# The cumulated-sum stage with tile 0 brought forward and the last output tile spread over later tiles

## The edit

Tile 0: the weights are split per projection n (three pieces) and not per block of rows; the first high part stands ahead of the exponentials of unit 62, its low part behind the codes of output tile 6, and tile 0 is transposed and split (turn(0), turned_low(0)) within the attention's last units; the other two pieces follow it. Output tile 6's last steps move from the attention into tile 0 of the stage. Output tile 7 is rounded in tiles 1 to 3 (two of its steps on ScalarE), transposed at the end of tile 3, projected at the end of tile 4, through the bank ps_t and not ps_y, and added in tile 5; the layer norms of tiles 6 and 7 are now made apart, in tiles 1 and 5. cumulate is cut in two: the sum of w stays behind the second projection and waits for the denominator, the sum of w*v stands behind the third. Feed-forward chunk 1 is converted in tile 7 and chunk 2 behind the last projection, each one place earlier than before.

```diff
                 if 2 <= u <= U:
                     turn_weights(u - 2)
                     turn_weights(u - 1)
+                if u == U:
+                    turn(0)
+                    pe.wait_ge(s_wpt, T - 2)
+                    turn_outputs(T - 2, ps_m)
...
-            if u == U:
-                pe.wait_ge(s_exp, 2 * U - 2)
-                turn(0)
-            if 1 <= t < T and step == 7:
+            if 1 <= t < T - 1 and step == 7:
                 if t == 1:
-                if t + 1 < T:
-                    pe.wait_ge(s_qt, t + 2)
-                else:
-                    pe.wait_ge(s_wpt, t - 1)
+                pe.wait_ge(s_qt, t + 2)
                 turn_outputs(t - 1, ps_m)
...
-        def weights_high(c):
-            nc.scalar.activation(qw_h[:, c], qw_raw[:, c], ACT.Copy).then_inc(s_qwh, 1)
-
...
             if u == LAST + 1:
+                act.wait_ge(s_qw, 16)
+                act.wait_ge(s_kt, U)
+                act.wait_ge(s_vps, 2 * B)
+                weights_high(0)
                 exponentials(u + 1)
...
             if u == U - 1:
-                act.wait_ge(s_qw, 16)
-                act.wait_ge(s_kt, U)
-                act.wait_ge(s_vps, 2 * B)
-                weights_high(0)
-                weights_high(1)
                 norm(0)
         turned_weights(U - 1)
         turned_weights(U)
-        weights_high(2)
-        weights_high(3)
-        norm(1)
...
+            if u == U:
+                turned_low(0)
+                v.tensor_copy(tri_r[:], tri[:]).then_inc(s_tri, 1)
             if t >= 2 and step == 0:
                 outputs_turned(t - 2, ps_m)
-            if t >= 2 and step == 1:
+            if t >= 2 and step == 1 and t < T:
                 outputs_projected(t - 2, ps_m)
                 residual(t - 2)
...
-            if t >= 1 and step == 2:
+            if 1 <= t < T and step == 2:
                 outputs_biased()
-            if u in (U - 1, U):
-                for c in range(2 * (u - U + 1), 2 * (u - U + 1) + 2):
-                    v.wait_ge(s_qwh, c + 1)
-                    v.tensor_tensor(qw_l[:, c], qw_raw[:, c], f32(qw_h[:, c]), ALU.subtract).then_inc(s_qwl, 1)
+            if u == U - 1:
+                weights_low(0)
+            if u == U + 2:
+                weights_low(1)
+                weights_low(2)
...
-    def cumulate(t):
-
+    def cumulate(t, i):
         if t == 0:
             nc.tensor.wait_ge(s_tri, 1)
         if t >= 1:
-            nc.tensor.wait_ge(s_y, t)
-        for i, bank_i in enumerate((ps_w, ps_wv)):
-            nc.tensor.wait_ge(s_sl, 2 * t + i + 1)
-            nc.tensor.matmul(bank_i[:], tri_r[:], sum_l[:, i], start=True, stop=False)
-            nc.tensor.matmul(bank_i[:], tri_r[:], sum_h[:, i], start=False, stop=True).then_inc(s_cum, 1)
+            nc.tensor.wait_ge(s_y if i else s_den, t)
+        dst = ps_wv if i else ps_w
+        nc.tensor.wait_ge(s_sl, 2 * t + i + 1)
+        nc.tensor.matmul(dst[:], tri_r[:], sum_l[:, i], start=True, stop=False)
+        nc.tensor.matmul(dst[:], tri_r[:], sum_h[:, i], start=False, stop=True).then_inc(s_cum, 1)
...
         else:
-            nc.tensor.wait_ge(s_wpt, T)
+            nc.tensor.wait_ge(s_wpt, T - 1)
         for c in range(KC):
             ins = nc.tensor.transpose(ps_y[:, c * P:(c + 1) * P], y_sb[:, t % 2, c * P:(c + 1) * P], ident[:])
         ins.then_inc(s_yps, 1)
+    def weights_high(n):
+        nc.scalar.activation(qw_h[:, :, n], qw_raw[:, :, n], ACT.Copy).then_inc(s_qwh, 1)
+
+    def weights_low(n):
+        nc.vector.wait_ge(s_qwh, n + 1)
+        nc.vector.tensor_tensor(qw_l[:, :, n], qw_raw[:, :, n], f32(qw_h[:, :, n]), ALU.subtract).then_inc(s_qwl, 1)
+
+    def near_outputs():
+        nc.scalar.wait_ge(s_oscale, 1)
+        act_c.link(nc.scalar.activation(near, o_b, ACT.Identity, bias=magic[:, 0:1], scale=o_inv[:]))
+        nc.scalar.activation(near, near, ACT.Identity, bias=magic[:, 1:2]).then_inc(s_onear, 1)
...
             nc.tensor.wait_ge(s_tlo, t)
+        if t == 5:
+            nc.tensor.wait_ge(s_oqT, T)
+        elif t == 6:
+            nc.tensor.wait_ge(s_wpt, T)
...
     def cumulation_sync(sp):
-        sp.wait_ge(s_qwl, KC)
+        sp.wait_ge(s_qwl, 3)
...
+    def turned_low(t):
+        nc.vector.wait_ge(s_thi, t + 1)
+        nc.vector.tensor_tensor(hT_l[:, t % 2].rearrange("p c n -> p (c n)"), ps_t[:],
+                                f32(hT_h[:, t % 2]).rearrange("p c n -> p (c n)"), ALU.subtract).then_inc(s_tlo, 1)
+
...
-        v.tensor_copy(tri_r[:], tri[:]).then_inc(s_tri, 1)
-        turned(0)
-        outputs_scale(T - 1)
+        steps = outputs_steps()
         for t in range(T):
+            if t == 4:
+                outputs_turned(T - 1, ps_t)
+            if t == 5:
+                outputs_projected(T - 1, ps_t)
+                residual(T - 1)
+                v.wait_ge(s_x1, T)
+                row_stats(T - 1)
+                norm_args(SEVENTH, RMS_EPS)
             if t >= 1:
                 weighted(t - 1)
+            if t == 1:
+                v.wait_ge(s_x1, T - 1)
+                row_stats(T - 2)
+                norm_args(SIXTH, RMS_EPS)
+            if t >= 2:
+                mixed(t - 2)
             if t >= 3:
                 y_low(t - 3)
-            if t >= 2:
-                mixed(t - 2)
+            if t == 1:
+                norm_roots(SIXTH)
+            if t == 5:
+                norm_roots(SEVENTH)
             if t == 3:
-                norm_roots(LATE)
-            if t == 0:
-                for go in outputs_steps():
-                    go()
+                steps[5]()
                 outputs_codes(T - 1)
-            if t == 2:
-                outputs_turned(T - 1, ps_y)
...
                 denominator(t - 1)
+            if t == 0:
+                outputs_projected(T - 2, ps_m)
+                residual(T - 2)
+                outputs_biased()
+            if t == 1:
+                outputs_scale(T - 1)
+                v.wait_ge(dve.sem, dve.n)
+                v.engine_nop().then_inc(s_oscale, 1)
             if t == 2:
-                outputs_projected(T - 1, ps_y)
-                residual(T - 1)
-                v.wait_ge(s_x1, T)
-                row_stats(T - 1)
-                norm_args(LATE, RMS_EPS)
+                v.wait_ge(s_onear, 1)
+                steps[2]()
+                steps[3]()
+                steps[4]()
...
         turned(0)
+        weights_high(1)
+        norm(1)
+        weights_high(2)
         for t in range(T):
             if t >= 3:
                 y_high(t - 3)
             if t >= 2:
                 reciprocal(t - 2)
             square(t, 0)
-            if t == 3:
-                norm_estimates(LATE)
+            if t == 1:
+                norm_estimates(SIXTH)
+            if t == 2:
+                near_outputs()
+            if t == 5:
+                norm_estimates(SEVENTH)
             if t + 2 < T:
                 norm(t + 2)
             if t == T - 1:
             root_scalar(mse[:, t], rq0[:, t])
             if t + 1 < T:
                 turned(t + 1)
+            else:
+                chunk_high(1)
             act.wait_ge(s_rk, t + 1)
             if t >= 2:
                 act.wait_ge(s_cum, 2 * t - 2)
                 act.wait_ge(s_den, t - 1)
             nc.scalar.activation(w_e[:, t % 2], bank(t, 0)[:], ACT.Exp, scale=rq[:, t, 0:1]).then_inc(s_we, 1)
             if t >= 1:
-                act.wait_ge(s_cum, 2 * t)
+                act.wait_ge(s_cum, 2 * t - 1)
             nc.scalar.activation(sum_h[:, 0], bank(t, 0)[:], ACT.Exp, scale=rq[:, t, 0:1]).then_inc(s_wh, 1)
             nc.scalar.activation(q_e[:, t % 2], bank(t, 1)[:], ACT.Exp, scale=nrq[:, t:t + 1]).then_inc(s_we, 1)
                     pe.wait_ge(s_we, 2 * tm + 2)
                 else:
                     pe.wait_ge(s_wv, tm + 1)
+            if t == 0:
+                pe.wait_ge(s_qwl, n + 1)
             for c in range(KC):
-                if t == 0 and n == 0:
-                    pe.wait_ge(s_qwl, c + 1)
                 ins = split3(bank(t, n)[:], hT_h[:, t % 2, c], hT_l[:, t % 2, c], qw_h[:, c, n], qw_l[:, c, n],
                              c == 0, c == KC - 1)
             ins.then_inc(s_qkv, 1)
             project(t, 0)
             project(t, 1)
             if t >= 1:
-                cumulate(t - 1)
+                cumulate(t - 1, 0)
             if t + 1 < T:
                 turn(t + 1)
-            if t == 1:
-                turn_outputs(T - 1, ps_y)
             project(t, 2)
-            if t == 2:
-                project_outputs(T - 1, ps_y)
+            if t >= 1:
+                cumulate(t - 1, 1)
             if t >= 2:
                 turn_y(t - 2)
+            if t == 3:
+                pe.wait_ge(s_tlo, t + 2)
+                turn_outputs(T - 1, ps_t)
+            if t == 4:
+                pe.wait_ge(s_tlo, t + 2)
+                project_outputs(T - 1, ps_t)
```

(58 more changed lines are left out.)

## The program it belongs to

```python
def _L0_xattn_ref(x, cond, wq, bq, wkv, bkv, wp, bp):
    ...
    o = jnp.einsum('bhnm,bmhd->bnhd', attn, v).reshape(B, N, C)
    out = _qdq(o) @ _qdq(wp).T + bp      # _qdq: scale by max/127 of a row, round, clip, scale back
    return out

def _L0_attn_ref(x, w_qkv, w_swiglu, w_out):
    qkv = _rms(x) @ w_qkv.T
    q, k, v = jnp.split(qkv, 3, axis=-1)
    q = _rms(q)
    k = _rms(k)
    w = jnp.exp(k)
    kv_cum = jnp.cumsum(w * v, axis=1)
    w_cum = jnp.cumsum(w, axis=1)
    y = jax.nn.sigmoid(q) * (kv_cum / (w_cum + 1e-06))
    uv = y @ w_swiglu.T
    u, g = jnp.split(uv, 2, axis=-1)
    return x + u * jax.nn.silu(g) @ w_out.T
...
x = x + _L0_xattn_ref(_layernorm(x, axis=-1), ctx_2048, ...)
x = x + _L0_attn_ref(_layernorm(x, axis=-1), ...)
```

## Baseline

| | |
|---|---|
| median of 3 (lowest to highest) | 768.81 us (767.63 to 769.02) |
| the profiled execution's own time | 766.28 us |
| its span | 764.5 us |
| mean granted clock of TensorE | 0.963 |
| busy: PE, DVE, ACT, POOL | 690.1, 495.5, 371.8, 320.7 us |
| chain of waits, share of the span: PE, DVE, ACT | 72%, 13%, 8% |

### One profiled run, no edit

One profiled execution on the slowest core, in us unless ns is written; L12 is line 12 of the kernel. 1 busy time (PEld: TensorE's weight loads), 2 busy tenths in 40 slices (PEclk: granted clock), 3 DMA queues, 4 the chain that ended last, 5 costly groups with the idle time before them and its releaser, 6 DMA issues.

```text
span 764.5 us, 12209 instructions
## 1 busy us (share of the span) xinstructions
PE 690.1 (90%) x4618; PEld 559.2 (73%) x4618; DVE 495.5 (65%) x866; ACT 371.8 (49%) x834; POOL 320.7 (42%) x230
## 2 busy tenths in 40 slices
PE   0889989999999999995989989999999999999860
PEld 0768878888888888874867767888887888888640
DVE  6888785647474735278588773354344698666688
ACT  5668766666656565655556662222222323222234
POOL 5864777474747470101001046443344255435000
PEclk9999999999999999996999999999999999999955
DMA  9030011410000000004000023322322223210002
GB/s 345 35 126 14 30 34 41 176 34 24 29 29 29 30 29 2 1 1 154 13 0 1 1 72 127 125 83 91 116 84 82 83 86 121 83 42 1 1 0 111
DMA packets 11226, 47.46 MB, mean 62 GB/s; under 512 B 1888, under 2 KB 2208, under 8 KB 10656
## 3 DMA queue, kind: packets, MB, share of 16 engines
q1 hardware_dynamic: 11168, 46.68, 17.5%
HBM read 44.58 MB, written 2.10 MB: 61 GB/s over the span
## 4 chain that ended last, share of the span: by engine, by line
PE 72%; DVE 13%; ACT 8%; issue 3%; POOL 2%; DMA 1%; ACTq 0%; DVEq 0%; POOLq 0%
PE ps_qkv L149 10%; PE ps_qkv L150 9%; PE ps_qkv L151 9%; PE ps_kv L149 4%; PE ps_kv L150 4%; PE ps_kv L151 4%; PE ps_o L677 4%; PE ps_s L628 3%; PE ps_pt L149 3%; PE ps_pt L150 2%; PE ps_pt L151 2%; PE ps_kv L662 2%; PE ps_pt L662 2%; ACT probs L864 1%; ACT q_f L770 1%
## 5 line engine op out<-in xcount | busy, mean ns | idle before, releaser
L1259 POOL TENSOR_TENSOR parts<-raw,parts 128x1536 fp32r<-128x1536 f32 (+1 forms) x38 | 116.8, 3080 | 165.0 <-ACT parts L1253 165.0
L149 PE MATMUL ps_kv<-parts 128*128 128x256 f32 (+1 forms) x256 | 90.2, 352 | 20.3 <-POOL parts L506 18.4
L149 PE MATMUL ps_qkv<-yT_h,parts 128*128 128x512 f32 x256 | 101.6, 397 | 3.7 <-POOL parts L1259 3.4
L151 PE MATMUL ps_qkv<-yT_h,parts 128*128 128x512 f32 x256 | 101.3, 396 | 0.0
L150 PE MATMUL ps_qkv<-yT_l,parts 128*128 128x512 f32 x256 | 101.2, 396 | 0.0
L1721 ACT ACTIVATE xf<-ps_qkv 128x512 f32<-128x512 f32 x32 | 19.0, 595 | 148.8 <-PE ps_qkv L151 148.8
L150 PE MATMUL ps_kv<-parts 128*128 128x256 f32 (+1 forms) x256 | 87.4, 341 | 0.0
L151 PE MATMUL ps_kv<-parts 128*128 128x256 f32 (+1 forms) x256 | 87.1, 340 | 0.0
L1775 DVE TENSOR_TENSOR z<-ps_qkv,xf 128x512 f32<-128x512 f32 x32 | 22.1, 691 | 98.4 <-PE ps_qkv L151 95.9
L1058 DVE TENSOR_REDUCE nmax<-ps_s 128x4 f32<-128x1024 f32 x31 | 38.0, 1224 | 54.7 <-PE ps_s L628 54.3
L506 POOL TENSOR_TENSOR parts<-c_raw,parts 128x1024 fp32r<-128x1024 f32 x16 | 38.5, 2406 | 74.8 <-ACT parts L753 74.6
(11 more groups left out here) (391 smaller groups left out, 1700.4 us busy)
## 6 DMA issues: line engine op xcount, KB each, us to landing
raw<-in_wffn SPq DMA_DIRECT2D x32, 768.0 KB, 4.3
c_raw<-in_ctxT SPq DMA_DIRECT2D x16, 512.0 KB, 3.4
raw<-in_wqkvT SPq DMA_DIRECT2D x1, 3072.0 KB, 11.4
raw<-in_wkvT SPq DMA_DIRECT2D x4, 512.0 KB, 8.1
out<-raw SPq DMA_DIRECT2D x8, 256.0 KB, 2.1
x_sb<-in_x SPq DMA_DIRECT2D x1, 1536.0 KB, 12.2
raw<-in_wq SPq DMA_DIRECT2D x1, 1024.0 KB, 6.5
raw<-in_wp SPq DMA_DIRECT2D x1, 1024.0 KB, 6.0
```

Of the source, the lines that this page charges most:

```text
L149: nc.tensor.matmul(out_ap, ll, rh, start=start, stop=False)
L151: return nc.tensor.matmul(out_ap, lh, rh, start=False, stop=stop)
L1259: ins = nc.gpsimd.tensor_tensor(f_l[:, n % NR, w], f_raw[:, n % NR, w], f32(f_h[:, n % NR, w]), ALU.subtract)
```

## Timing with the edit

The edit saved 1.2% of the run time.

The changed kernel took 759.17 us (median of four, 757.66 to 760.86), the kernel before 768.22 us beside it; the ratio is 0.9878, 95% interval 0.9863 to 0.9894, so by the ratio 9.4 us (8.1 to 10.5) were won. The profiled execution took 760.86 us, the slowest of the four.

A forecast was written before the change was run, and what follows sets the result against it. TensorE was taken to bound the stage, its waits ended by VectorE's order of work or a weight split. 5.4 + 2.2 + 3.4 - 2.2 = 8.8 us won, so 768.8 becomes 760.0 us, range 755.5 to 765.

The forecast's parts named there:

- The hand-over into the stage: Start of the stage: with one piece of weights split, TensorE goes on almost at once after the attention; 5.4 us won.
- The sum of w waiting for the denominator: Inside the stage: TensorE's waits of the w sum for the preceding y go; 2.2 us won.
- Chunks 1 and 2 converted earlier: End of the stage: both TensorE waits for GpSimd's low parts of these chunks go; 3.4 us won.
- Output tile 7 in tile 5: Tile 5: added VectorE work and ScalarE's wait start tile 6 1.5 to 2 us late; with tile 2, 2.2 us lost.
- The clock: At the hand-over: TensorE's clock, below full (0.70), stays so for a like time and adds nothing.
- the rival's mechanism: Tiles 1 and 5: root chain stalls both engines, clock drops, over 9 us come back, about 771 us; chance slower 0.04.

## Afterwards

### Why the time was forecast well, and the steps that were wrong

The prediction said 760.0 us, the kernel took 759.2 us. That the two agree is luck: one step held, two were sized too small, one had the wrong sign in this kernel, the largest single effect was not in it, and the errors cancel. The profiled executions, cut into stretches (us, each column from where the one before it ends), show it:

| kernel | first scores of unit 62 to first projection | to up(0) | to up(3) | to the end |
|---|---|---|---|---|
| before | 19.95 | 85.4 | 29.0 | 290.2 |
| before, operands' addresses as in the change | 19.94 | 85.5 | 28.6 | 283.4 |
| changed | 13.20 | 89.4 | 30.5 | 283.4 |
| changed, addresses put back | 11.61 | 87.3 | 26.7 | 290.2 |
| changed, chunks 1 and 2 late | 11.64 | 87.6 | 28.4 | 283.4 |
| changed, addresses put back and chunks late | 13.05 | 89.6 | 28.8 | 290.1 |

Put to these stretches, the forecast's terms were -5.4, +0.6, -4.0 and 0 us (1.6 of the 2.2 us of waits for the sum of w stand in the second, 0.6 in the third); the change brought -6.8, +4.0, +1.5 and -6.8 us.

- **Main cause of the time won, not foreseen: the addresses of the matmul operands.** Moving two small buffers into an outer scope moved the feed-forward's operands from 32 bytes past a multiple of 64 to a multiple of 64. That alone, put into the kernel before as 32 unused bytes with no instruction changed, gave 761.9 us in place of 768.4, 6.7 us (5.6 to 7.8) where the whole change gave 9.4. The matmuls went from 0.233 to 0.227 us, in a stage whose instructions the change does not touch, and from up(3) to the end 6.8 us are gone in the profile, which come back when the addresses are put back. The change's other shift, hT off a multiple of 64, slowed 288 projection matmuls from 0.229 to 0.234 us, 1.4 us by that count; but from the first projection to up(0) the two kernels with a full clock took 87.6 us with it and 87.3 without, so little of that is lost. The Trainium skill's page "SBUF — State Buffer", section "Operand start alignment", asks for a multiple of the element size, and says that this is about legality, not speed. Both placements here are legal by it, and the runs show the speed.
- **The hand-over into the stage, forecast at 5.4 us: right in mechanism, too small.** The forecast was that the first projection would follow the attention almost at once, since only a third of the weights has to be split ahead of it. From the first scores of unit 62 to the first projection it took 19.95 us before and 13.20 us after, 6.75 us less. The forecast took the clock there as unchanged; it was not. In the changed kernel's profile it was at half (1.2 GHz) from 348.4 to 358.7 us. In three profiles of kernels with the same hand-over (with the addresses put back, with both chunks late, with chunk 2 alone late) it was at half for 3.4 us only, and the hand-over took 11.6 us, 8.3 us less than before.
- **The sum of w waiting for the denominator, forecast at 2.2 us: right.** The three waits of 2.2 us in total are gone; 0.2 us is left for that sum.
- **Chunks 1 and 2 converted earlier, forecast to win 3.4 us: wrong for this kernel, where it loses.** With both conversions put back alone the kernel took 755.7 us in place of 759.2. The profiles put 2.1 us of that where the chunks are (up(0) to up(3): 30.5 against 28.4 us). Another 3.4 us of the 5.3 us between the two profiled executions stand in the hand-over and in tiles 0 and 6, where the two kernels have the same instructions and the clock was at half for longer in the one profile; they are not the chunks' doing. The prediction saw that TensorE waited for GpSimd and not what runs beside GpSimd. The low parts, 4.71 and 5.08 us and 0.4 us apart, lie on VectorE's chain for tile 6 and tile 7: operations with two operands in SBUF went from 0.69 to 1.76 us, y came late, TensorE waited 3.7 us and then worked at half clock from 454.3 to 461.1 us. The loss is no fixed price, though. With the operands' addresses put back, the same early chunks took 760.0 us and late ones 762.9, and up(0) to up(3) took 26.7 against 28.8 us: there the splits fell on other operations, TensorE waited 1.8 us in place of 3.7, and early was a gain of 2.1 us (the clock included, which stayed full with them early and was at half for 3.4 us with them late). What was wrong is to book the end of a wait as a gain without asking which VectorE operations the split will meet; the two kernels with early chunks, whose instructions are the same, differed in that. The Trainium skill, "SBUF — State Buffer", section "Who interferes with whom", states that a VectorE instruction with two SBUF inputs contends with a GpSimd instruction that reads SBUF, that the port pair they share is an exclusive lock, and that `tensor_scalar` can contend too, in its 2-port modes. By that rule the trace agrees: with chunk 2 alone late, 128x2 operations of 0.16 us lasted 1.21 to 1.23 us beside GpSimd pieces of 1.26 us, the TENSOR_SCALAR among them (0.17 us before, 1.21 us there) as well.
- **Output tile 7 in tile 5, forecast to give back 1.5 to 2 us, with some tenths in tile 2 (2.2 us in all): the place right, the cost too small.** Tile 5's first projection to tile 6's took 10.35 us before and 12.79 us after; ScalarE stood 5.08 us waiting for tile 7's root ahead of the square, and TensorE waited 2.2 us for tile 6. Not foreseen: the transpose of tile 7's codes waits 1.8 us in tile 3, because it shares its bank with tile 4's hT and must wait for its low part. Tile 3 took 12.85 us in place of 11.58; tile 2, which lost its share of that work, 11.09 in place of 11.98. From tile 1's first projection to tile 6's it took 57.7 us in place of 54.2, 3.5 us more, although 1.2 us of waiting for the sum of w is gone from that stretch.
- **The clock.** The forecast took it as unchanged at the start. It was the rival's mechanism, a fall of the clock at the gaps, that came true in part: half for 3.4 us in tile 6 and 6.8 us behind the wait for y. The same kernel with only its operands' addresses put back ran without both falls, although it too waited 2.5 us ahead of tile 6.

The schedule's own share can't be given as one number. With the old addresses it is 7.1 us (4.9 to 9.4) as the change has it and 4.2 us (2.6 to 5.8) with the chunks late. With the chunks late, 4.2 us and the 6.7 us of the addresses make 10.9 us, and both together measured 12.7 us (11.5 to 13.8): the two add up within the noise. With the chunks early, 7.1 and 6.7 us would make 13.8, and the change gave 9.4 us. So the two effects meet in the early chunks, which win 2.1 us with the old addresses and lose 2.1 with the new ones in the profiles, and perhaps in the falls of the clock; what sets a fall off in one execution and not in another was not tried and stays open. So does the reason why the addresses matter to TensorE: the runs show that they do, for either operand, not how.

### What to carry to other kernels

After any change to allocations, compare the distance between matmul starts in a stage that the change does not touch; if it moved, look at the operands' addresses modulo 64 before crediting the schedule, and align the operands of the hottest matmuls. Before moving GpSimd's work earlier, read what VectorE does in that stretch: 4 to 5 us of GpSimd splits laid onto a chain of two-operand VectorE operations can cost more than TensorE's wait for GpSimd, and in two kernels with the same order of instructions it went either way, so measure it in the kernel in which it will stay. A time that comes out as forecast is not evidence for the terms of its sum.

### What the runs showed of the hardware that was not expected

- Matmuls with a 128x512 fp32r moving operand came 0.227 us apart in the feed-forward with operands at a multiple of 64 bytes and 0.233 us apart with the moving or the stationary one 32 bytes past it, at a granted clock of 1.00; the duration of one in the record went with it (390 and 396 ns as the means from 480 to 700 us for the up matmuls).
- A VectorE operation on 128x2 elements, 0.16 us where no GpSimd subtraction ran, lasted 1.21 to 1.23 us beside a GpSimd subtraction of 1.26 us per piece.
- Ten executions of one kernel differed by 6 us (760.76 to 767.02), with the mean granted clock between 0.959 and 0.969.
